# Planning TensorE's order in a causal attention with separate delays per engine and a half-microsecond preference for score tiles

### Which function is being tuned?

```python
attn = jnp.einsum('bqhd,bkhd->bhqk', q, k) * scale        # D = 8
attn = jnp.where(causal, attn, -jnp.inf)
attn = jax.nn.softmax(attn, axis=-1)
out = jnp.einsum('bhqk,bkhd->bqhd', attn, v).reshape(B, T, C)
return out @ Wo + bo
```

### Which lines change?

The single delay between engines of the planning model, 0.2 us, becomes three: after TensorE (`pe`), after ScalarE (`act`) and after VectorE (`dve`). For the first attention they are 0.02, 0.2 and 0.14 us; the second attention keeps 0.2 for all three. The argument `lead`, which is taken off the priority number of a score tile (the lowest number among those that can start within 0.1 us of the first goes next), becomes 0.5 where it was 0.0. Two modelled costs move a little. No instruction is added or removed: only the order changes, and with it the waits.

```diff
-HOP = 0.2
+Back = namedtuple("Back", "pe act dve")
+ALIKE = Back(0.2, 0.2, 0.2)
+BACK = Back(0.02, 0.2, 0.14)
...
-            start = max([pe, bank_free() + HOP] + [done[one] + HOP for one in needs])
+            start = max([pe, bank_free() + back.dve] + [done[one] + back.dve for one in needs])
             choices.append((start, dve - start - lead, item))
         if n < len(steps) and n - probs < len(values) and steps[n][0] in rows:
-            start = max(pe, exps[-st_banks] + HOP if len(exps) >= st_banks else 0.0, rows[steps[n][0]])
+            start = max(pe, exps[-st_banks] + back.act if len(exps) >= st_banks else 0.0, rows[steps[n][0]])
             choices.append((start, act - start, ("ST", n, i, 0)))
...
-                dve = max(dve, pe + HOP) + on_dve
+                dve = max(dve, pe + back.pe) + on_dve
...
-            act = max(act, pe + HOP, values[n - probs] + HOP if n >= probs else 0.0) + banks[i][1]
+            act = max(act, pe + back.pe, values[n - probs] + back.pe if n >= probs else 0.0) + banks[i][1]
...
-            on_dve = sum(0.08 + 1.04e-3 * width for _, _, _, width, _, _ in pieces)
+            on_dve = sum(0.075 + 1.04e-3 * width for _, _, _, width, _, _ in pieces)
...
-        timed.append((b, [(columns(width), 0.05 + 0.84e-3 * width)] * len(some), 4 * columns(of_head), len(diagonal(n)),
+        timed.append((b, [(columns(width), 0.03 + 0.875e-3 * width)] * len(some), 4 * columns(of_head), len(diagonal(n)),
...
-    order = mixed_order(todo, timed, S_BANKS, ST_BANKS, PROBS, len(plan.units(0)), 4.2, 0.0, aside_of_tail, NG - 1, 6)
+    order = mixed_order(todo, timed, S_BANKS, ST_BANKS, PROBS, len(plan.units(0)), 4.2, 0.5, aside_of_tail, NG - 1, 6, back=BACK)
```

More of the change, by code:

```diff
@@ L10 @@
+from collections import namedtuple
 from contextlib import ExitStack
@@ L541, in take, with mixed_order @@
                                          bias=self.w["factors"][:, CK2:CK2 + 1])
-HOP = 0.2
-def mixed_order(todo, steps, s_banks, st_banks, probs, first_units, transfer, lead, chain, after, ahead, sum_banks=2):
+Back = namedtuple("Back", "pe act dve")
+ALIKE = Back(0.2, 0.2, 0.2)
+BACK = Back(0.02, 0.2, 0.14)
+def mixed_order(todo, steps, s_banks, st_banks, probs, first_units, transfer, lead, chain, after, ahead, sum_banks=2, back=ALIKE):
     free, exps, values, whole = [], [], [], []
@@ L578, in mixed_order @@
                 pool = chain_at = max(pool, chain_at) + cost
-            chain_at += HOP
+            chain_at += back.dve
             stage += 1
@@ L582, in mixed_order @@
         if chain_at is not None and stage < len(chain):
-            at = max(pe, chain_at, bank_free() + HOP if chain[stage][0] == "PE" else 0.0)
+            at = max(pe, chain_at, bank_free() + back.dve if chain[stage][0] == "PE" else 0.0)
             choices.append((at, -0.5, chain[stage][1]))
         if turn in maxima:
-            choices.append((max(pe, bank_free() + HOP, maxima[turn] + HOP), -1.0, ("MT", turn, 0, 0)))
+            choices.append((max(pe, bank_free() + back.dve, maxima[turn] + back.dve), -1.0, ("MT", turn, 0, 0)))
         if given < len(todo):
             item, (_, _, costs, needs) = todo[given][0], todo[given]
-            start = max([pe, bank_free() + HOP] + [done[one] + HOP for one in needs])
+            start = max([pe, bank_free() + back.dve] + [done[one] + back.dve for one in needs])
             choices.append((start, dve - start - lead, item))
         if n < len(steps) and n - probs < len(values) and steps[n][0] in rows:
-            start = max(pe, exps[-st_banks] + HOP if len(exps) >= st_banks else 0.0, rows[steps[n][0]])
+            start = max(pe, exps[-st_banks] + back.act if len(exps) >= st_banks else 0.0, rows[steps[n][0]])
             choices.append((start, act - start, ("ST", n, i, 0)))
@@ L596, in mixed_order @@
             b = steps[v][0]
-            start = max(pe, whole[v] + HOP, sums[b - sum_banks] + HOP if b - sum_banks in sums else 0.0)
+            start = max(pe, whole[v] + back.act, sums[b - sum_banks] + back.act if b - sum_banks in sums else 0.0)
             choices.append((start, (probs - (n - v)) * sum(a for _, a in steps[v][1]), ("PV", v, 0, 0)))
         if turned_back in sums:
-            choices.append((max(pe, bank_free() + HOP, sums[turned_back] + HOP), 0.4, ("ON", turned_back, 0, 0)))
+            choices.append((max(pe, bank_free() + back.dve, sums[turned_back] + back.act), 0.4, ("ON", turned_back, 0, 0)))
         if not choices:
@@ L612, in mixed_order @@
             pe = start + chain[stage][2]
-            dve = max(dve, pe + HOP) + chain[stage][3]
+            dve = max(dve, pe + back.pe) + chain[stage][3]
             free.append(dve)
-            chain_at = dve + HOP
+            chain_at = dve + back.dve
             stage += 1
@@ L621, in mixed_order @@
             if kind == "K":
-                act = max(act, pe + HOP) + on_act
-                dve = max(dve, act + HOP) + on_dve
+                act = max(act, pe + back.pe) + on_act
+                dve = max(dve, act + back.act) + on_dve
             else:
-                dve = max(dve, pe + HOP) + on_dve
+                dve = max(dve, pe + back.pe) + on_dve
             free.append(dve)
@@ L628, in mixed_order @@
             if kind == "Q":
-                act = max(act, dve + HOP) + on_act
-                pool = max(pool, act + HOP) + 0.67
+                act = max(act, dve + back.dve) + on_act
+                pool = max(pool, act + back.act) + 0.67
                 done[item] = pool + 2.8
@@ L636, in mixed_order @@
             pe = start + 0.11
-            dve = max(dve, pe + HOP) + 0.28
+            dve = max(dve, pe + back.pe) + 0.28
             free.append(dve)
@@ L642, in mixed_order @@
             pe = start + 0.45
-            dve = max(dve, pe + HOP) + 0.75
+            dve = max(dve, pe + back.pe) + 0.75
             free.append(dve)
@@ L653, in mixed_order @@
                 if selections:
-                    pool = max(pool, act + HOP) + 0.64 * selections
+                    pool = max(pool, act + back.act) + 0.64 * selections
                 whole.append(pool if selections else act)
@@ L662, in mixed_order @@
             if a + 1 == len(steps) or steps[a + 1][0] != b:
-                act = max(act, pe + HOP) + 0.6
+                act = max(act, pe + back.pe) + 0.6
                 sums[b] = act
```

### Where does the old version spend its time?

The page is one execution under the profiler, slowest core; times in us unless marked ns, Lnnn a source line. Parts: engine busy times, 40 slices in busy tenths (PEclk is TensorE's granted clock), DMA queues, the critical chain, the costliest instruction groups (busy, mean ns, idle before and its releaser), DMA issues. The chain is left out here.

```text
span 496.3 us, 8133 instructions; the slowest of 8 cores (493.3 to 496.3 us)
## 1 busy us (share of the span) xinstructions
PE 428.9 (86%) x2623; PEld 205.7 (41%) x2623; DVE 351.0 (71%) x966; ACT 309.1 (62%) x569; POOL 193.1 (39%) x234
## 2 busy tenths in 40 slices
PE   1856999899997889999999999935778999977996
PEld 0312334233343244444444444411343555435884
DVE  5399999998976658698556775655877777316773
ACT  2674897398986755655555665526463678546763
POOL 9005365024613225455554555532220212113874
PEclk9987999899999999999999999976689799995999
DMA  5334421203100062000000000000000000000000
GB/s 139 89 85 97 113 72 44 64 2 95 50 1 0 2 185 76 1 2 0 1 0 3 1 1 0 1 1 0 17 12 1 7 7 7 2 1 1 2 1 13
DMA packets 11754, 14.80 MB, mean 30 GB/s; under 512 B 2592, under 2 KB 10272, under 8 KB 11392
## 3 DMA queue, kind: packets, MB, share of 16 engines
q1 hardware_dynamic: 11712, 14.29, 11.1%
HBM read 12.53 MB, written 0.13 MB: 26 GB/s over the span
## 5 line engine op out<-in xcount | busy, mean ns | idle before, releaser
L2081 POOL TENSOR_TENSOR hl_moe<-hidden_moe,hh_moe 128x512 f16<-128x512 f32 x66 | 76.8, 1164 | 71.3 <-ACT hh_moe L1861 70.3
L974 ACT ACTIVATE prob_attention<-ps 128x512 f32<-128x512 f32 x144 | 74.7, 606 | 22.3 <-PE ps L922 21.9
L1861 ACT ACTIVATE hh_moe<-hidden_moe 128x512 f16<-128x512 f32 x66 | 41.6, 630 | 60.5 <-DVE hidden_moe L2024 59.7
L2024 DVE TENSOR_TENSOR hidden_moe<-ps,gated_moe 128x512 f32<-128x512 f32 x64 | 44.2, 691 | 38.9 <-DVE gated_moe L2016 30.2
L897 PE MATMUL ps<-k_stack,q_stack 128*128 128x512 f16 (+1 forms) x192 | 54.0, 353 | 10.3 <-DVE half_max_attention L1067 5.6
L1067 DVE CUSTOM_DVE_ANT_0 junk_attention<-ps,w_causal 128x512 bf16<-128x512 f32 (+3 forms) x128 | 54.8, 483 | 4.4 <-PE ps L897 4.0
L922 PE MATMUL ps<-q_stack,k_stack 128*128 128x512 f16 (+2 forms) x192 | 49.1, 332 | 1.3 <-ACT prob_attention L974 1.0
L1527 PE MATMUL ps<-x_halves,wh 128*128 128x512 f16 x132 | 50.0, 379 | 0.0
L1528 PE MATMUL ps<-x_halves,wl 128*128 128x512 f16 x132 | 50.0, 379 | 0.0
L1529 PE MATMUL ps<-x_halves,wh 128*128 128x512 f16 x132 | 50.0, 379 | 0.0
L1103 POOL TENSOR_SCALAR_AFFINE_SELECT prob_attention<-prob_attention 128x512 f32<-128x512 f32 x32 | 20.0, 638 | 70.2 <-ACT prob_attention L974 70.2
(11 more groups left out here) (266 smaller groups left out, 813.5 us busy)
## 6 DMA issues: line engine op xcount, KB each, us to landing
raw_weights_attention<-in_experts SPq DMA_DIRECT2D x33, 192.0 KB, 2.7
w_pick<-in_pick SPq DMA_DIRECT2D x1, 1024.0 KB, 12.6
q_stack<-q_flat SPq DMA_DIRECT2D x16, 64.0 KB, 2.0
w_k_decay<-in_k_decay SPq DMA_DIRECT2D x1, 960.0 KB, 10.3
w_b_wu<-in_b_wu SPq DMA_DIRECT2D x1, 864.0 KB, 6.9
q_stack<-max_neg_attention SPq DMA_DIRECT2D x36, 1.0 KB
x_tok<-in_x SPq DMA_DIRECT2D x2, 256.0 KB, 3.0
w_b_wq<-in_b_wq SPq DMA_DIRECT2D x1, 512.0 KB, 3.7
```

The source lines that it names most:

```text
L974: nc.scalar.activation(prob[:, n % PROBS, i, 0:width], bank(S_BANKS + t % ST_BANKS)[:, 0:width], ACT.Exp, scale=scale).then_inc(exp_done, 1)
L1861: nc.scalar.activation(hh[:, u % RING, :], hidden[:, u % RING, :], ACT.Copy).then_inc(high_done, 1)
L2024: nc.vector.tensor_tensor(hidden[:, u % RING, :], turn_bank("P", u)[:, 0:width], gated[:, u % RING, :], ALU.mult)\
L2081: nc.gpsimd.tensor_tensor(hl[:, u % RING, :], hidden[:, u % RING, :], hh[:, u % RING, :], ALU.subtract)\
```

### How fast was the old version?

| what | before |
|---|---|
| median of 3 runs | 498.19 us (498.17 to 498.93) |
| the profiled execution's own time | 497.98 us |
| its span on the slowest core (core 4) | 496.3 us |
| spans of the eight cores | 493.3 to 496.3 us |
| busy in the span: TensorE, VectorE, ScalarE, GpSimd | 428.9, 351.0, 309.1, 193.1 us |

### Did it help?

Change in run time: -0.28%.

The changed kernel takes 497.16 us (median of 21 runs), the kernel before 498.17 us on the same chips (21 runs). The ratio of the two is 0.9972, 95% interval 0.9962 to 0.9982: faster by 1.4 us, between 0.9 and 1.9 (the ratio compares the means of 20 runs each; the two medians differ by 1.0 us).

A forecast was written before the change was run, and what follows sets the result against it. With the work unchanged, only idle stretches of the limiting engine could shrink, VectorE's row maxima being the deciding chain. 498.2 - 2 = 496.2 us, taken as 496.6 since the order elsewhere may lose part; range 494.3 to 499.4 us.

The forecast's parts named there:

- The work put off: Attention, 150 to 160 us: TensorE is busy for only 7.33 us, so work put off finds room there.
- A score tile moved forward: Attention, 100 to 110 us: TensorE is busy 10.00 of 10 us, so this delays other work and ScalarE, at 9.47, waits.
- VectorE's waits of 6.8 us: Attention, VectorE waiting for score tiles (3.7 + 3.1 us): earlier tiles take away about a third, some 2 us.
- The exponentials put off: Attention: they fall into ScalarE's idle stretches (10.16 us before 95.19; 3.10 and 1.09 before 156.74) and cost nothing.
- Everything behind the last maximum: End of each stretch: transfer, exponentials, values and turn back follow VectorE's last row maximum at a fixed length.
- The new delays: Planning model: they matter less, since with a backlog on each engine the order goes by the backlog; no size given.
- The counter-case: Attention's full TensorE stretch: preference starves ScalarE, last turn back 1.5 us later, 499.7 us; slower by over 0.2% had chance 0.25.

### Why was the prediction right, and which of its steps were not?

The prediction named 496.6 us (494.3 to 499.4) and faster as the likeliest; measured were 497.16 us and a gain of 0.28% (0.18 to 0.38). Direction and size came out, but the path to them was only partly the one described, and the size was in part luck.

The main cause: the attention is worked off in eight blocks, each with score tiles and their row maxima first, then the turning of the maxima, transposed scores, exponentials and values; TensorE makes the score tiles of the last block while it still has transposed scores and value steps of the block ahead to do. Before the change TensorE was full up to the last score tile of the attention (busy for 51.76 of 52.15 us) and then idle for 2.5 us in three waits, before the last block's transposed scores could start. The stretch with these waits is called the drain here. The changed order puts 1.9 us of work (five tiles of transposed scores, one value step; 2.1 us in the trace) off from the full stretch into those waits. The last block's transposed scores start 2.8 us earlier (153.48 for 156.26 us), and the attention ends 2.5 us earlier, counted from its first row maxima (130.4 us before, 127.9 after). Crossing the two orders showed that it takes both halves of this: with the new order only up to the last score tile the last maximum came 2.5 us earlier and the attention ended where it had (175.07 us, 130.3 us from the first maxima), and with the new order only behind that tile it ended 0.4 us later at full clock, and the kernel was slower by 0.85%.

Step by step:

- The work put off finds room between 150 and 160 us, where TensorE is busy for 7.33 of 10 us. Right, and this is where the gain comes from: it is busy for 9.45 us with the change. With the changed order from the second half's first block on alone, 2.2 of the 2.5 us were there.
- A score tile moved forward between 100 and 110 us pushes other work back, since TensorE is busy for 10.00 of 10 us. Right: it still is, and ScalarE is busy for 9.42 us there where it was for 9.47. What this row means was read too weakly, though. Where TensorE is full, the last score tile comes earlier by the TensorE time that is put off behind it. That can be counted from the two orders, and is a better basis than a share of VectorE's waits. It is not exact: the last maxima came 2.6 us earlier for 1.9 counted, of which 0.3 hangs on the first half and the rest was not traced. And with five tiles and one value step moved by hand from just ahead of the last score tile to just behind it, that tile came 2.2 us earlier but its maxima only 0.9, for VectorE had waited only 0.79 us for it and had a backlog of its own.
- VectorE's waits of 6.8 us fall by about a third, some 2 us. This step failed in size: they are 5.6 us, 1.2 less. That the sum came near the result is luck: the attention gained more than the 2 us, and the slowest core passed on less of it.
- The exponentials put off fall into ScalarE's two idle stretches, which both end with the row maxima. Half right. The stretch of 10.16 us before the second half became 7.81 us, but at its beginning: its end moved by 0.3 us, and with the first half of the old order kept, and the stretch at 9.57 us, only 0.3 of the 2.5 us were lost. The 3.10 us in the drain did not end with the maxima at all, but with a value matmul of the block ahead: with the new order only up to the last score tile the maxima came 2.5 us earlier and this wait was still 2.92 us. It went when the drain's order changed.
- Everything behind the last maximum follows at a fixed length. This step failed. It was 25.8 us before and 26.0 after, which looks fixed, but 28.3 us with the new order up to the last score tile alone, 27.0 with the preference for score tiles alone and 27.2 with five tiles and one value step moved by hand. TensorE follows one order, and the turning of the maxima waits behind whatever was put in front of it: with the work moved by hand it ran 2.6 us behind the last maximum instead of 1.0.
- The new delays matter less. With the delays and costs alone nothing was gained (130.5 us for 130.4). With the preference alone the attention ends 1.4 us earlier, and the time is that of the whole change within its interval (ratio 0.9971, 0.9947 to 0.9995). In the trace the delays and costs add the remaining 1.1 us, so they matter only together with the preference. Which of the delays and costs does it was not tried.
- The counter-case was that ScalarE is starved and the last turn back comes 1.5 us later (its own terms, half of 6.8 less 2, make 1.4). It didn't come with the change. The work moved by hand did end 0.5 us later, but because the turning of the last maxima stood behind it.

The attention's 2.5 us became 1.4 in the time. The median span of a core is 492.7 us after (20 runs) and 495.3 before (7), as if a typical core had gained all of it; the slowest of eight gained less, 495.35 for 496.1. The profiled run after shows how: on core 7 the attention ends at 174.5 us, 1.7 later than on core 1, and it needs another 321.1 us behind it where the quickest core needs 318.0; before, this second part took 318.1 to 321.2 us. That part's code is the same, and its spread was there before. Why the slow cores gained less than the typical one was not settled. A span can also move by a microsecond without the attention: with the new order only up to the last score tile the median span was 493.9 us (two runs, 496.42 and 497.57 us in all) though the attention gained next to nothing. So the experiments show what shortened the attention; that this and nothing else made the 1.4 us of the whole kernel is likely from its size, but not shown.

### What carries over to other kernels?

Where one engine is full up to a milestone and idle just behind it, count from the two instruction orders how much of its work moves across the milestone, and set that beside the idle time behind. Here 1.9 us were moved, 2.5 us stood idle, and 2.5 us were won, so the count gives the size and not the exact number. Then look at two more things. What is put off must stand in the waits and not in front of the instruction that opens the next stage, or all of it is lost again: in the two runs in which it stood in front, the attention took 130.3 and 130.9 us, for 130.4 before any change. And the engine that takes over at the milestone must have been waiting, or it can't follow: of the 2.2 us that the hand-made move won for the last score tile, 0.9 reached its maxima. A long wait, as ScalarE's ten microseconds here, is worth little if its end is set by something else: shortening it by 2.4 us at its beginning went with 0.3 us at most.

### What did the runs show of the hardware?

A short idle stretch can cost more than itself. With the new order only behind the last score tile TensorE waited 1.18 and 1.59 us, with 0.8 us of work in between, and on four of eight cores the granted clock then went from 1.00 to 0.50 (1.2 of 2.4 GHz) for some nine microseconds and cost 3.8 us, while four other cores ran through the same order at 1.00. In the kernel before, with three waits of 0.7 to 1.0 us in the drain, no core lost its clock there. The Trainium skill describes the pattern for longer waits, on DMA, in "TensorE: Matmul & The Clock Gate", section "HAM oscillation — how this bites in real kernels": a wait sends the clock down and the next piece of work starts at half rate. The trace of that run agrees on the half rate (a value step took 1.94 us for 1.06), with waits of 1.18 and 1.59 us, and shows that the same waits do it on some cores and not on others.

The granted clock was low in a second place, at the end of ScalarE's wait for the second half's first block. On core 4 before TensorE was busy there for 5.12 of the 6 us from 90 to 96 us, and for 4.07 of the 6 us ahead of them. From 90 to 96 us every core of the kernel before had a granted clock of 0.50 to 0.72; after the change four cores kept 1.00. Where the low clock lasted beyond 96 us (clearly so on three cores before, two after), the next block's maxima followed after 19.3 us (core 5 before) and not 18.4 (core 4), and after 19.0 (core 7 after) and not 17.8 (core 1).

The delay behind TensorE depends on what is called its end. Two lines of the kernel before, core 4, a score tile of 512 columns and VectorE's reduction of it, for which VectorE had been waiting:

```profile
80.64 0.38 PE L897 MATMUL ps<-k_stack,q_stack 128*128 128x512 f16 x1
...
81.05 0.69 DVE L1067 CUSTOM_DVE_ANT_0 junk_attention<-ps,w_causal 128x512 bf16<-128x512 f32 x1 [0.68 <-PE ps L897]
```

From start to start it is 0.41 us. Behind the end that the record gives (0.38 us) this is a delay of 0.03 us, near the new 0.02; but the planning model has the matmul end after 0.215 us, the pitch of matmuls in a row, and behind that the delay is 0.2, the old value. The Trainium skill says in "Perfetto Trace Analysis", section "Tensor Engine Instruction (MATMUL, LD_WEIGHTS)", that a matmul's end in a profile is computed and not observed; no run here can show its true end. An order planned with 0.2 for this delay and all else as changed was not tried.
